# ScalarE in place of VectorE for the normalisation ahead of the transposes in the last stage of a fused attention and expert block

### Which function is being tuned?

```python
# x: (4, 2048, 256) f32, 16 heads of 16, 8 experts of which 2 are taken for each batch
x = x + layernorm(attention(layernorm(x)))          # causal; called x1 in the kernel
y = layernorm(x)                                    # (x - mean) / sqrt(var + 1e-5)
idx = top_k(y[:, 0, :] @ Wr + br, 2)                # two experts per batch, from its first row
h = gelu(y @ W1[idx] + b1[idx])
x = x + layernorm(sum(h @ W2[idx] + b2[idx]) / 2)
```

### What was edited?

The normalisation of `x1` into `y` in stage c moves to ScalarE, as rstd * x + shift, four activations of 128x256, with shift = -mean * rstd from one small instruction on VectorE. The reciprocal stays on VectorE. On ScalarE the four stand behind the step's GELU and ahead of the roots of chunk n + 3; in step 0 they stand behind the roots. The two normalisations ahead of stage c stay as they are.

```diff
@@ -74,6 +74,7 @@
         self.var = sb(name + "_var", [P, held * tiles], F32)
         self.std = sb(name + "_std", [P, held * tiles], F32)
         self.rstd = sb(name + "_rstd", [P, held * tiles], F32)
+        self.shift = sb(name + "_shift", [P, held * tiles], F32)
 
     def variance(self, chain, src, var_done, i=0):
 
@@ -103,6 +104,19 @@
         own = slice(i * self.tiles, (i + count) * self.tiles)
         chain.mark(self.nc.vector.reciprocal(self.rstd[:, own], self.std[:, own]))
         chain.wait()
+
+    def centre(self, ready, i=0):
+
+        own = slice(i * self.tiles, (i + 1) * self.tiles)
+        self.nc.vector.scalar_tensor_tensor(out=self.shift[:, own], in0=self.mean[:, own], scalar=-1.0,
+                                            in1=self.rstd[:, own], op0=ALU.mult, op1=ALU.mult).then_inc(ready, 1)
+
+    def scale_by_scalar(self, src, dst, i=0):
+        for t in range(self.tiles):
+            at = i * self.tiles + t
+            last = self.nc.scalar.activation(dst[:, t], src[:, t], ACT.Identity, bias=self.shift[:, at:at + 1],
+                                             scale=self.rstd[:, at:at + 1])
+        return last
 
     def scale(self, src, dst, i=0):
         for t in range(self.tiles):
@@ -1478,6 +1492,7 @@
         var_a, var_x, var_f = sem("c_var_a"), sem("c_var_x"), sem("c_var_f")
         std_a, std_x, std_f = sem("c_std_a"), sem("c_std_x"), sem("c_std_f")
         norm_a = sem("c_norm_a")
+        shifted = sem("c_shifted")
         y_turned = sem("c_y_turned")
         yT_done = sem("c_yT_done")
         stood = sem("c_stood")
@@ -1586,17 +1601,18 @@
                 v.wait_ge(x1_done, n + 1)
                 ln_x.variance(Chain(v, chain_x, (n - FRONT) * LN_MARKS), x1[:, c], var_x)
 
-            def normalise_x1(b, c, n):
-
-                wait_for(v, y_turned, n - TURNED)
+            def scale_x1(b, c, n):
+
+
                 if n < FRONT:
                     v.wait_ge(front.std_x1, n)
                     front.norm_x1.invert(chain_of_front, n)
-                    front.normalise_x1(n)
+                    front.norm_x1.centre(shifted, n)
                 else:
                     v.wait_ge(std_x, n + 1 - FRONT)
-                    ln_x.normalise(Chain(v, chain_x, (n - FRONT) * LN_MARKS + LN_MARKS - 1), x1[:, c], y
-                                   ).then_inc(y_done, 1)
+                    wait_for(v, y_done, n)
+                    ln_x.invert(Chain(v, chain_x, (n - FRONT) * LN_MARKS + LN_MARKS - 1))
+                    ln_x.centre(shifted)
 
             def experts_end(b, c, n):
 
@@ -1649,7 +1665,7 @@
             chunks.invert_sums(v, NPAIR - 1)
             for b, c in STEPS:
                 if ahead(b, c, 2):
-                    normalise_x1(*ahead(b, c, 2))
+                    scale_x1(*ahead(b, c, 2))
                 if to_route(b, c) is not None:
                     front.route(v, to_route(b, c), psA[0:1, 0, 0:E])
                 if ahead(b, c, 3):
@@ -1694,6 +1710,14 @@
                         act.wait_ge(var_f, n + 1 + h)
                         ln_last[h].root(consts.eps, std_f)
 
+            def normalise_x1(b, c, n):
+                act.wait_ge(shifted, n + 1 - TURNED)
+                wait_for(act, y_turned, n - TURNED)
+                if n < FRONT:
+                    front.norm_x1.scale_by_scalar(x1[:, c], y, n).then_inc(y_done, 1)
+                else:
+                    ln_x.scale_by_scalar(x1[:, c], y).then_inc(y_done, 1)
+
             def copy_y(b, c, n):
                 act.wait_ge(y_turned, n + 1 - TURNED)
                 nc.scalar.copy(yT[:, :, c], psT[:, :, :]).then_inc(yT_done, 1)
@@ -1703,8 +1727,12 @@
                 n = b * NC + c
                 if n < UNLED:
                     gelu(b, c, n)
+                if n > 0 and ahead(b, c, 2):
+                    normalise_x1(*ahead(b, c, 2))
                 if ahead(b, c, 3):
                     roots(*ahead(b, c, 3))
+                if n == 0:
+                    normalise_x1(*ahead(b, c, 2))
                 if ahead(b, c, 2):
                     copy_y(*ahead(b, c, 2))
                 if n >= UNLED - 1 and n < LAST:
```

### What does the profiler show before the change?

How to read it: one execution, slowest core, us unless ns; L and a number is a source line. 1 busy time by engine, 2 the same in 40 slices (tenths; PEclk the granted TensorE clock), 3 DMA queues, 4 the chain that set the end, 5 groups by cost and what they waited for, 6 DMA issues and landing times. The chain is left out here.

```text
span 1990.0 us, 39435 instructions
## 1 busy us (share of the span) xinstructions
PE 1950.9 (98%) x15684; PEld 854.6 (43%) x15684; DVE 1784.6 (90%) x3574; ACT 1365.3 (69%) x1655; POOL 295.6 (15%) x358
## 2 busy tenths in 40 slices
PE   9999999999999999999999999999999998999998
PEld 6655333333333333333333333333333343667665
DVE  7876999999999999999999999999999985799984
ACT  5766757777777777777777777777777767333432
POOL 4333101011111111010111111110101211322100
PEclk9999999999999999999999999999999999999999
DMA  6877606040404124250504041232506213344321
GB/s 180 255 220 209 136 11 123 16 93 9 92 23 85 44 55 68 35 88 11 93 9 92 16 91 42 58 61 42 92 7 136 82 38 119 85 127 124 96 69 43
DMA packets 151706, 162.93 MB, mean 82 GB/s; under 512 B 58466, under 2 KB 124386, under 8 KB 151522
## 3 DMA queue, kind: packets, MB, share of 16 engines
q1 hardware_dynamic: 146658, 151.98, 32.7%
q0 software_dynamic: 4864, 8.44, 1.9%
HBM read 100.03 MB, written 60.29 MB: 81 GB/s over the span
## 5 line engine op out<-in xcount | busy, mean ns | idle before, releaser
L628 DVE TENSOR_REDUCE b_pmax<-b_ring 128x1 f32<-128x512 f32 (+4 forms) x2282 | 1329.0, 647 | 62.3 <-PE b_ring L618 51.1
L1339 ACT ACTIVATE b_prob<-b_psS 128x1024 f32<-128x1024 f32 (+3 forms) x1280 | 1084.8, 895 | 359.3 <-PE b_psS L1382 353.9
L1382 PE MATMUL b_psS<-g_qT,g_kT 33*128 33x512 bf16 (+7 forms) x5120 | 832.8, 348 | 9.8 <-ACT b_prob L1339 7.7
L618 PE MATMUL b_ring<-g_kT,g_qT 64*128 64x512 bf16 (+3 forms) x2498 | 712.1, 348 | 3.9 <-DVE b_pmax L628 2.1
L1399 PE MATMUL b_psO<-b_prob,g_v 128*32 128x512 f32 (+3 forms) x5120 | 595.5, 540 | 0.4 <-ACT b_outT L1349 0.3
L1382 PEld LDWEIGHTS b_psS<-g_qT,g_kT 64*128 64x128 bf16 (+1 forms) x5120 | 295.6, 94 | 462.7 <-ACT b_prob L1339 349.4
L1309 POOL TENSOR_SCALAR_AFFINE_SELECT b_prob<-b_prob 128x512 f32<-128x512 f32 x256 | 163.4, 638 | 1296.6 <-ACT b_prob L1339 1296.3
L618 PEld LDWEIGHTS b_ring<-g_kT,g_qT 64*128 64x128 bf16 x2498 | 220.5, 94 | 251.4 <-DVE b_pmax L628 177.7
L616 PE MATMUL b_ring<-later,query_of 64*128 64x128 bf16 x988 | 190.6, 219 | 2.0 <-DVE b_pmax L628 1.5
L1399 PEld LDWEIGHTS b_psO<-b_prob,g_v 128*32 128x32 f32 x5120 | 103.2, 108 | 168.0 <-issue 133.5
L1753 PE MATMUL c_psH<-c_yT,c_w1e 128*128 128x512 f32 x256 | 116.7, 604 | 10.4 <-ACT c_hT L1674 7.5
(11 more groups left out here) (162 smaller groups left out, 1055.9 us busy)
## 6 DMA issues: line engine op xcount, KB each, us to landing
qk_parts<-a_parts SPq DMA_DIRECT2D x64, 384.0 KB, 4.5
g_qT<-qk_parts SPq DMA_DIRECT2D x184, 128.0 KB, 4.5
g_kT<-qk_parts SPq DMA_DIRECT2D x184, 128.0 KB, 5.0
out_sums<-b_outT SPq DMA_DIRECT2D x64, 256.0 KB, 2.9
v_ones<-a_v SPq DMA_DIRECT2D x16, 544.0 KB, 5.8
g_v<-v_ones SPq DMA_DIRECT2D x32, 272.0 KB, 4.9
a_x<-in_L_attn_x SPq DMA_DIRECT2D x16, 512.0 KB, 4.9
c_x<-in_L_attn_x SPq DMA_DIRECT2D x15, 512.0 KB, 5.0
```

Source lines behind the costliest of these rows:

```text
L618: ins_ = self.nc.tensor.matmul(to, groups.qT[own, g, h // 2, 0, t * P:(t + 1) * P], groups.kT[own, g, h // 2, 0, pc * CH:pc * CH + w], sta ...
L628: self.nc.vector.tensor_reduce(pmax[:, c % 2].rearrange("p (h t) n -> p h t n", t=TT)[:, heads[0]:heads[-1] + 1:2, qt, pc], bank[:, 0:k * ...
L1339: nc.scalar.activation(prob[:, j % PBUF, 2 * s:2 * s + 2, off:CH], psS[:, 2 * s:2 * s + 2, off:CH], ACT.Exp).then_inc(exp_done, 1)
L1382: ins_ = nc.tensor.matmul(psS[:, 2 * s + p, off:CH], kT[own, g, s, ab, kt * P:(kt + 1) * P], qT[own, g, s, ab, c * CH + off:(c + 1) * CH], ...
```

### How long did it take before?

| what | value |
|---|---|
| median of 3 timed runs (lowest, highest) | 1991.49 us (1989.31, 1994.93) |
| profiled execution: own time, span | 1991.74 us, 1990.0 us |
| busy share of the span: TensorE, VectorE, ScalarE, GpSimd | 98%, 90%, 69%, 15% |
| one step of stage c on TensorE without a wait (1881.59 to 1899.69): hidden, outer, turn_y, project | 6.87 + 6.91 + 0.87 + 3.46 us |
| steps from one `c_ln_x_rstd` to the next, from 1756.27 on | 20.0, 19.0, 18.1, 18.2, 20.1 us |
| TensorE waits of stage c, all in hidden | GELU 7.5 us in 8 places, ScalarE's queue 2.6 us, a load 0.2 us |
| the `c_ln_a_rstd` at 1837.03 to the end of `c_ln_f_var` | 8.5 us |
| from there to the end of that step's fourth GELU, at 1852.35 | 6.8 us |
| granted TensorE clock | 1.00 up to 1940, 0.91 behind it |

### What was expected?

The prediction took stage c as bound by a loop over engines closing in 18.5 us, against TensorE's 18.1. Its terms, 3 - 2.8 + 1.6 - 1.2 - 0.3 = +0.3 us, gave 1992.0 us, within 1987 to 1998.

### Did it help?

New time over old: 1.0078, so slower.

| | before | after |
|---|---|---|
| median (lowest to highest) | 1991.38 us (1989.31 to 1994.93) | 2007.40 us (2004.66 to 2009.47) |
| ratio, 95% interval | | 1.0078 (1.0059 to 1.0097) |
| profiled execution: span | 1990.0 us | 2005.7 us |

A forecast was written before the change was run, and what follows sets the result against it.

The forecast's parts named there:

- VectorE's gain is waited away: Stage c: VectorE sheds four passes, 3.20 us in collisions, about 1.4 otherwise, but waits as much; sum +0.3 us.
- The price of the four activations: ScalarE, stage c: about 1.6 us for four, so 3.2 us from the GELU's end to VectorE's restart.
- Eight ordinary steps lose 0.3 to 0.5 us each: Stage c, ordinary steps: VectorE restarts later, as in step 8 at 1855.5 instead of 1854.96; +3 us in all.
- step 2 wins 0.3 back for a collision: Stage c, step 2: it had a collision of VectorE with GpSimd and gains 0.3 us.
- Steps 3 and 7, with the choice of experts, gain 1.4 us each: Stage c, steps 3 and 7: the choice of experts runs while ScalarE scales; -1.4 us each, -2.8 together.
- step 11 is even: Stage c, step 11: neither gain nor loss.
- Step 12 loses the full price of the four: Stage c, step 12: VectorE already waits 2.10 us for the root there and loses the full 1.6 us.
- Step 0 gains 1.2 us: Stage c, step 0: the four activations stand behind the roots, a gain of 1.2 us.
- The strongest way to a slower kernel: Stage c: GpSimd's multiply hits VectorE's next work, twelve steps lose 1.5 us each, about 2009 us; slower by over 0.3%: 0.14.

### Why was the prediction wrong?

The forecast was 1992 us, no change, within 1987 to 1998; the kernel took 2007.40 us against 1991.38.

The main cause of the 16 us is where the four activations stand in ScalarE's queue: ahead of the root of the attention's variance, which VectorE needs next. With that root alone moved ahead of them the kernel took 1991.75 us, 15.6 us less than the changed kernel (13 us by the ratios to the kernel before). Not all of this is the longer wait as such. The changed kernel's queue also passed on a collision with GpSimd, which the better order kept off the path. And 2.7 us of it lie in step 1, mostly from a slow stretch of TensorE that this kernel's trace does not have; that the order prevented it isn't shown. The other 12.7 us lie in the twelve steps behind.

The forecast had this wait, but three terms of its sum failed. It put step 0 at -1.2 us, without following ScalarE's queue to TensorE, and steps 0 and 1 together came out at +5.0. It sized the longer queue of the later steps at +1.5 us (3 - 2.8 + 1.6 - 0.3), and it came out at +6.2. And its sum had nothing for new collisions with GpSimd, and they came to about 4 us.

Point by point:

- **VectorE's gain is waited away.** Forecast and seen: VectorE was 23.7 us less busy and waited 38.2 us for this root, against 5.1 us before. It lost more than it gained.
- **The price of the four activations: mis-sized.** The forecast was 1.6 us for four, and a loop of 18.5 us per step against TensorE's own 18.1. They took 588 ns each and 2.06 us for four, so from the fourth GELU's end to VectorE's restart it was 3.6 us instead of 3.2, and the loop took 18.9 us. The 1.6 us are four times 382 ns, 1.53 us, and one surcharge of about 90 ns for a bias vector (690 ns with one against 598 ns without, at 128x512 before); each of these activations has two vector operands, a scale and a bias. The Trainium skill, "ScalarE: Activation LUTs", section "What ACT_TABLE_LOAD costs", puts an activation at 186 ns plus 0.833 ns for each column plus about 93 ns for each such operand, and lets neighbours overlap by about 93 ns. By that an estimate for 256 columns is 585 ns for one and 2.06 us for four; this trace's 588 ns and 2.06 us agree.
- **Eight ordinary steps lose 0.3 to 0.5 us each, about 3 us; step 2 wins 0.3 back for a collision.** Too low. With step 0 mended (its four activations put ahead of the root of the next chunk, for which they need not wait) and GpSimd's multiply of the attention sums cut to one column of 512, so that only the queue of the later steps is left, seven of these steps lost 0.7 to 1.0 us each and step 2 lost 0.2, together 6.0 us. That kernel was 6.0 us above the one before (1996.54 against 1990.56), although it no longer had the collisions that the one before has.
- **Steps 3 and 7, with the choice of experts, gain 1.4 us each; step 11 is even.** Steps 3 and 7 gained 0.9 us each and step 11 lost 0.2. The choice does run while ScalarE scales, as forecast, but the longer activations held VectorE's restart in step 7 back to 1847.85, 3.6 us behind the GELU, there too.
- **Step 12 loses the full price of the four.** Right in kind: 1.8 us against a forecast of 1.6.
- **Step 0 gains 1.2 us: the term that was furthest off.** The forecast looked only at VectorE, which did start 0.7 us earlier on the attention. It did not follow ScalarE's queue to TensorE: in step 0 the four stand behind a root that waits for the variance of the next chunk, so their result `y`, which TensorE turns, was ready at 1710.7, and TensorE, free at 1707.4, waited 3.40 us. Its clock then fell to 0.50 for a while, and steps 0 and 1 together were 5.0 us longer than before. With step 0 mended and the multiply cut they were 1.2 us shorter than before, the forecast's gain. With the better order of steps 1 to 12 in place, mending step 0 took the kernel from 1991.75 to 1986.69 us, 5.1 us. Without it the same mend brought only 2.0 us (2007.40 to 2005.37), because the later steps then met GpSimd's multiply at worse moments: with the multiply cut as well it was 1996.54 us.
- **The strongest way to a slower kernel, about 2009 us.** Its time was close by luck, since its reason did not hold. It had every collision with GpSimd stay on the path. Cutting the multiply to one column brought 2.7 us (2004.70); in the changed kernel's trace the collisions cost 3.6 us, nearly all in step 6, behind one that caught the small instruction that makes the shift.

By the traces, the 15.7 us at the start of the last `turn_y` are made up of 0.5 us of a later start of stage c, 3.6 us in step 0, 1.4 us in step 1, 6.2 us of the queue (the last twelve steps with step 0 mended and the multiply cut, less those of before), and the 4.0 us that remain, mostly collisions. The shares of a single trace are rough, since the clock's falls differ from run to run: with the root ahead TensorE waited the same 3.42 us in step 0 and its clock stayed at 1.00.

### What carries over to other kernels?

Work moved from a full engine to one with idle time can still hold the full engine up. Here it did, until it stood behind the one instruction in the new engine's queue that the full engine waits for next: that position was worth 15.6 us, and with step 0 mended too the same move made the kernel 0.24% faster than before. For each moved instruction, ask for both neighbours: who waits for what now stands behind it, and what it itself now waits for by standing behind something. Check the first and last turn of a pipeline by themselves, since their queues differ. A loop over engines that closes above the bottleneck's own step has no slack for the rest. Here it closed at 18.9 us against TensorE's 18.1, and collisions with GpSimd cost 3.6 us in the changed kernel's trace and 8.8 us with step 0 mended alone; with the root ahead a step with a collision stayed at 18.1 us.

### What did the runs show of the hardware?

- A VectorE instruction of 128x4, 0.16 us elsewhere, took 2.37 us when it began 0.01 us behind a GpSimd multiply of 2.35 us, and ended 0.03 us behind it: it waited out the multiply, however small its own work. Behind a multiply cut to one column it took 0.16 us. The Trainium skill, "SBUF — State Buffer", section "SBUF: two separate sides", says that the two engines share one pair of ports as an exclusive lock, held for a whole instruction, which a VectorE instruction with two inputs from that memory also needs when the GpSimd one reads it; the trace agrees, as the shift reads two (the mean and rstd) and the multiply reads two.
- TensorE's clock fell to 0.50 in the changed kernel after it had stood idle for 3.40 us, and again around its waits of 2.56 and 4.79 us. But with the root ahead it stood idle for 3.42 us in the same place and kept 1.00. In these traces such a wait cost its length and, in some of them, up to 2.8 us more behind it.
- Four activations with vector scale and bias from 128x256 to 128x256 take 2.06 us on ScalarE, against about 1.4 us for VectorE's four passes over the same tile, which made the moved work longer as well as differently placed.
